# Down products of a pixel block's FFN as three rounded products each, with VectorE and GpSimd making the rests

## The diff under test

Each fp32 down product becomes three fp32r products: high weights by high gelu, low weights by high gelu, high weights by low gelu. The weights are split once, on VectorE. For the first half of an image ScalarE runs every gelu twice, once to fp32 and once to fp32r, and VectorE subtracts them. For the second half VectorE rounds the gelu by a copy, and GpSimd subtracts, after the power of the norm. TensorE makes the second half's down products one `refine` later, ahead of the next image's second hidden half, and the first half's after the second hidden half. The stores of the result are made by halves.

```diff
--- before.py
+++ after.py
@@ -200,6 +200,21 @@
         def act2(t, m):
 
             return probs[:, HB * t + m, :]
+
+        second_high = [q_stack[:, 1, i, :, :, :].rearrange("p a b f -> p (a b f)") for i in range(2)]
+        second_low = [k_stack[:, 2, 1, 0:HALF], k_stack[:, 2, 1, HALF:2 * HALF], q_high[:, HALF:2 * HALF],
+                      q_low[:, HALF:2 * HALF]]
+
+        def act2_high(t, m):
+
+            part = slice(HALF * (m % 2), HALF * (m % 2) + HALF)
+            return k_stack[:, 0, m // 2, part] if t == 0 else second_high[m // 2][:, part]
+
+        def act2_low(t, m):
+
+            return k_stack[:, 1, m // 2, HALF * (m % 2):HALF * (m % 2) + HALF] if t == 0 else second_low[m]
+
+        w2_high, w2_low = k_stack[:, 2, 0, 0:HIDDEN], k_stack[:, 2, 0, HIDDEN:2 * HIDDEN]
 
         averager = sb("averager", [128, 32])
         rms_in, rms_out, mean_eps, eps, neg_halves = (sb(name, [128, 16]) for name in (
@@ -279,9 +294,10 @@
         normed1_ready, normed2_ready = sem("normed1_ready"), sem("normed2_ready")
         act1_rounded, act1_split, normed2_rounded, normed2_split = (
             sem("act1_rounded"), sem("act1_split"), sem("normed2_rounded"), sem("normed2_split"))
+        act2_split, act2_rounded = [sem("act2_split0"), sem("act2_split1")], sem("act2_rounded")
         conv_ready, conv_taken, hidden_ready, act2_ready, ffn_ready, result_ready, result_out = (
             sem("conv_ready"), sem("conv_taken"), sem("hidden_ready"), sem("act2_ready"), sem("ffn_ready"),
-            sem("result_ready"), sem("result_out"))
+            sem("result_ready"), [sem("result_out0"), sem("result_out1")])
 
         def run(eng, slot, lead_in, refine, project_last=lambda: None):
             for b in range(-2, IMAGES - 1):
@@ -638,9 +654,16 @@
                 if part == 3:
                     normalise(IMAGES - 1)
 
+            def rests_of_second_gelu(c):
+                for m in range(HB):
+                    pool.wait_ge(act2_rounded, c * HB + m + 1)
+                    nc.gpsimd.tensor_tensor(out=act2_low(1, m), in0=act2(1, m), in1=act2_high(1, m).bitcast(fp32),
+                                            op=ALU.subtract).then_inc(act2_split[1], 1)
+
             def refine(c):
                 if norms(c):
                     inverse_rms(CHAINS + c)
+                rests_of_second_gelu(c)
 
             def project_last():
                 for t in range(NT):
@@ -912,10 +935,12 @@
             def down(c, t):
                 at_least(pe, result_ready, c * NT + t)
                 for m in range(HB):
-                    pe.wait_ge(act2_ready, c * (NT * HB) + (t * HB + m + 1))
-                    at = 128 * m
-                    mm = nc.tensor.matmul(psum[:, OUT_BANK, :], w2[:, at:at + 128], act2(t, m),
-                                          start=(m == 0), stop=(m == HB - 1))
+                    pe.wait_ge(act2_split[t], c * HB + m + 1)
+                    features = slice(128 * m, 128 * m + 128)
+                    out, first, last = psum[:, OUT_BANK, :], m == 0, m == HB - 1
+                    nc.tensor.matmul(out, w2_high[:, features], act2_high(t, m), start=first, stop=False)
+                    nc.tensor.matmul(out, w2_low[:, features], act2_high(t, m), start=False, stop=False)
+                    mm = nc.tensor.matmul(out, w2_high[:, features], act2_low(t, m), start=False, stop=last)
                 mm.then_inc(ffn_ready, 1)
 
             def sum_squares(first, second, out):
@@ -958,8 +983,8 @@
                     sums_of(0)
                     pe.wait_ge(acc_taken, UNITS * NT)
                     pe.wait_ge(ffn_weights_in, 48)
+                    pe.wait_ge(weights_split, 3)
                     down(0, 0)
-                    down(0, 1)
                     return
                 if c == 1:
                     pe.wait_ge(proj_taken, IMAGES * NT)
@@ -969,9 +994,9 @@
                 hidden(c, 0)
                 if norms(c):
                     sums_of(c)
+                down(c - 1, 1)
+                hidden(c, 1)
                 down(c, 0)
-                hidden(c, 1)
-                down(c, 1)
 
             def project_last():
                 b = IMAGES - 1
@@ -987,6 +1012,7 @@
             nc.tensor.matmul(misc[:, 0:1], wp[:, :], params[:, V_B:V_B + 1], start=True, stop=True).then_inc(bias_ready, 1)
             pe.wait_ge(bias_taken, 1)
             run(pe, slot, lead_in, refine, project_last)
+            down(IMAGES - 1, 1)
 
 
         @block.scalar
@@ -1077,13 +1103,18 @@
                     act.wait_ge(hidden_ready, c * (NT * HB) + (t * HB + m + 1))
                     if m == 0:
                         at_least(act, ffn_ready, c * NT + (t - 1))
-                    nc.scalar.activation(act2(t, m), psum[:, HIDDEN_BANKS[m], :], ACT.Gelu,
-                                         bias=params[:, FFN_B1 + m:FFN_B1 + m + 1]).then_inc(act2_ready, 1)
-
-            def store(c):
-                act.wait_ge(result_ready, c * NT + NT)
+                    gelu = nc.scalar.activation(act2(t, m), psum[:, HIDDEN_BANKS[m], :], ACT.Gelu,
+                                                bias=params[:, FFN_B1 + m:FFN_B1 + m + 1])
+                    if t == 0:
+                        gelu = nc.scalar.activation(act2_high(0, m), psum[:, HIDDEN_BANKS[m], :], ACT.Gelu,
+                                                    bias=params[:, FFN_B1 + m:FFN_B1 + m + 1])
+                    gelu.then_inc(act2_ready, 1)
+
+            def store(c, t):
+                act.wait_ge(result_ready, c * NT + t + 1)
                 settled(act, ffn_weights_in, 16)
-                act.dma_start(d["out"][one(c)].squeeze(0), result).then_inc(result_out, 16)
+                act.dma_start(d["out"][one(c)].squeeze(0)[:, HALF * t:HALF * t + HALF],
+                              result[:, HALF * t:HALF * t + HALF]).then_inc(result_out[t], 16)
 
             def activate(n):
 
@@ -1122,12 +1153,14 @@
                     square_behind(0)
                 else:
                     square_in_front(c)
-                    store(c - 1)
+                    store(c - 1, 0)
                     square_behind(c)
                     gelu_hidden(c, 0)
                     if has_image(c + FIRST - 1):
                         activate(c + FIRST - 1)
                 gelu_hidden(c, 1)
+                if c > 0:
+                    store(c - 1, 1)
                 if c == 0:
                     activate(FIRST - 1)
                 if has_image(c + CONV - 1):
@@ -1148,8 +1181,10 @@
                                  bias=params[:, PROJ_B:PROJ_B + 1]).then_inc(bias_taken, 1)
             act.wait_ge(bias_taken, 1)
             run(act, slot, lead_in, refine, project_last)
-            store(IMAGES - 1)
-            act.wait_ge(result_out, 16 * IMAGES)
+            store(IMAGES - 1, 0)
+            store(IMAGES - 1, 1)
+            act.wait_ge(result_out[0], 16 * IMAGES)
+            act.wait_ge(result_out[1], 16 * IMAGES)
 
 
         @block.vector
@@ -1323,6 +1358,7 @@
                     square_of(0, square1)
                     square_of(1, square2)
                 if part == 2:
+                    split_weights(3, w2, w2_high, w2_low)
                     take_sums(2)
                     norm_in_front(2)
                     norm_behind(0)
@@ -1346,17 +1382,30 @@
                 if c == 0:
                     take_sums(CHAINS)
                     dve.wait_ge(scores_ready, UNITS * TILES)
-                output_half(c, 0)
+                rests_of_first_gelu(c)
+                if c > 0:
+                    output_half(c - 1, 1)
                 if has_image(c + FIRST - 1):
                     activate(c + FIRST - 1)
                 if has_image(c + CONV - 1):
                     norm_behind_rest(c + CONV - 1)
-                output_half(c, 1)
+                round_second_gelu(c)
+                output_half(c, 0)
+
+            def round_second_gelu(c):
+                for m in range(HB):
+                    dve.wait_ge(act2_ready, c * (NT * HB) + HB + m + 1)
+                    nc.vector.tensor_copy(act2_high(1, m), act2(1, m)).then_inc(act2_rounded, 1)
+
+            def rests_of_first_gelu(c):
+                for m in range(HB):
+                    dve.wait_ge(act2_ready, c * (NT * HB) + m + 1)
+                    nc.vector.tensor_tensor(out=act2_low(0, m), in0=act2(0, m), in1=act2_high(0, m).bitcast(fp32),
+                                            op=ALU.subtract).then_inc(act2_split[0], 1)
 
             def output_half(c, t):
                 dve.wait_ge(ffn_ready, c * NT + t + 1)
-                if t == 0:
-                    at_least(dve, result_out, c * 16)
+                at_least(dve, result_out[t], c * 16)
                 nc.vector.scalar_tensor_tensor(out=result[:, HALF * t:HALF * t + HALF], in0=psum[:, OUT_BANK, :],
                                                scalar=params[:, FFN_B2:FFN_B2 + 1], in1=image_of_x(c, HALF * t, HALF),
```

(1 more changed line is left out.)

## What the kernel has to compute

```python
h = gelu(rmsnorm2d(x, norm1_w))
x = x + conv1x1(h, conv_w, conv_b)          # 128 -> 128
h = rmsnorm2d(x, norm2_w)
h = gelu(conv1x1(h, ffn_w1, ffn_b1))        # 128 -> 512, "hidden"
x = x + conv1x1(h, ffn_w2, ffn_b2)          # 512 -> 128, "down"
return x
```

## The kernel as it stood

| what | value |
|---|---|
| time, median of 3 runs | 1641.73 us (1641.14 to 1643.22) |
| time of the profiled execution | 1642.38 us |
| its span, first to last instruction | 1640.1 us |
| granted TensorE clock, mean | 0.986 |
| busy over the span: PE / VectorE (DVE) / ScalarE (ACT) / GpSimd (POOL) | 1603.1 / 1441.1 / 1340.7 / 339.6 us |
| chain that ended last, from 1450 us on: down / hidden and convolution / sums | 48.1% / 44.3% / 5.8% |
| ScalarE pass over a 128x1024 tile: gelu, gelu to fp32r, rounded copy, square | 1.060, 1.043, 1.036, 1.062 us |
| VectorE: convolution or output plus residual, 128x512 | 0.751 us |
| VectorE: norm of an image in front / behind, 128x1024 | 1.376 / 1.280 us |
| VectorE idle for the sums of squares, per image | 50.8 us in 16 = 3.2 us |

### Its profile

How to read it: one execution, slowest core, us unless ns; L and a number is a source line. 1 busy time by engine, 2 the same in 40 slices (tenths; PEclk the granted TensorE clock), 3 DMA queues, 4 the chain that set the end, 5 groups by cost and what they waited for, 6 DMA issues and landing times.

```text
span 1640.1 us, 29742 instructions
## 1 busy us (share of the span) xinstructions
PE 1603.1 (98%) x10626; PEld 673.6 (41%) x10626; DVE 1441.1 (88%) x2416; ACT 1340.7 (82%) x2479; POOL 339.6 (21%) x413
## 2 busy tenths in 40 slices
PE   6999999999999999999999999999999998899999
PEld 3333333333333333333333333333434333455555
DVE  6999999999999999999999999999999993455552
ACT  1488888889888888898888898888898887576664
POOL 4102121211111212121212111211111131322230
PEclk8799999999999999999999999999999998999999
DMA  6233433333333333333333333333333321333321
GB/s 117 34 47 60 61 60 61 60 61 60 61 61 61 60 61 60 61 60 60 61 61 60 61 60 61 47 61 48 61 47 61 47 63 30 90 110 117 109 94 70
DMA packets 58610, 105.91 MB, mean 65 GB/s; under 512 B 32864, under 2 KB 33632, under 8 KB 58464
## 3 DMA queue, kind: packets, MB, share of 16 engines
q1 hardware_dynamic: 56064, 95.38, 34.1%
q10 hardware_dynamic: 2400, 8.65, 1.4%
HBM read 34.48 MB, written 9.05 MB: 27 GB/s over the span
## 4 chain that ended last, share of the span: by engine, by line
PE 91%; DVE 4%; SPq 2%; DMA 1%; issue 1%; ACT 0%; POOL 0%; DVEq 0%; ACTq 0%; POOLq 0%
PE psum L790 30%; PE psum L774 20%; PE psum L756 17%; PE psum L917 7%; PE psum L676 4%; DVE maxes L1182 3%; PE psum L888 2%; PE psum L890 2%; PE psum L889 2%; PE psum L668 2%; PE psum L711 2%; SPq L391 2%; PE psum L925 1%; PE psum L752 1%; DMA q_stack<-rows 1%
## 5 line engine op out<-in xcount | busy, mean ns | idle before, releaser
L1182 DVE TENSOR_REDUCE maxes<-psum 128x1 f32<-128x512 f32 x2048 | 1257.6, 681 | 43.9 <-PE psum L756 27.8
L1070 ACT ACTIVATE probs<-psum 128x512 f32<-128x512 f32 x2048 | 1076.4, 599 | 141.3 <-PE psum L774 127.7
L774 PE MATMUL psum<-q_stack,k_stack 64*128 64x512 f32 x2048 | 687.5, 437 | 3.7 <-DMA q_stack<-rows 2.2
L756 PE MATMUL psum<-k_stack,q_stack 62*128 62x512 f32 x2024 | 684.5, 437 | 0.7
L790 PE MATMUL psum<-probs,values 128*32 128x512 f32 (+1 forms) x5120 | 574.0, 520 | 0.0
L774 PEld LDWEIGHTS psum<-q_stack,k_stack 64*128 64x128 f32 x2048 | 330.4, 185 | 314.3 <-ACT probs L1070 270.3
L756 PEld LDWEIGHTS psum<-k_stack,q_stack 62*128 62x128 f32 x2024 | 330.3, 186 | 250.5 <-DVE maxes L1182 224.0
L790 PEld LDWEIGHTS psum<-probs,values 128*32 128x32 f32 x5120 | 101.0, 108 | 194.6 <-issue 189.6
L513 POOL CAST parts<-neg_max 128x16 fp32r<-128x16 f32 x64 | 12.6, 196 | 540.0 <-DVE neg_max L1161 540.0
L917 PE MATMUL psum<-probs,first_weights 128*128 128x512 f32 x256 | 116.6, 598 | 0.9 <-DVE raw L1360 0.9
L1080 ACT ACTIVATE probs<-psum,params_sb 128x512 f32<-128x512 f32 x128 | 81.9, 685 | 20.7 <-PE psum L890 14.6
(11 more groups left out here) (103 smaller groups left out, 998.2 us busy)
## 6 DMA issues: line engine op xcount, KB each, us to landing
k_stack<-k_high SPq DMA_DIRECT2D x128, 128.0 KB, 5.2
q_stack<-q_high SPq DMA_DIRECT2D x128, 128.0 KB, 4.0
values<-inv_rms_rows SPq DMA_DIRECT2D x32, 512.0 KB, 4.9
x_sb<-in_x SPq DMA_DIRECT2D x16, 512.0 KB, 7.7
q_stack<-q_low SPq DMA_DIRECT2D x64, 128.0 KB, 6.3
q_stack<-rows SPq DMA_DIRECT2D x512, 2.0 KB
attn<-raw SPq DMA_DIRECT2D x128, 64.0 KB, 2.3
inv_den<-inv_den_rows SPq DMA_DIRECT2D x128, 64.0 KB, 2.3
```

The source lines that it names most:

```text
L756: nc.tensor.matmul(bank_of(max_place[tile]), q_stack[used, place, p, chunk % 4, chunk // 4, :], k_stack[used, place, p, HALF * key_half:HA ...
L774: nc.tensor.matmul(psum[:, tile % BANKS, :], k_stack[used, place, p, 128 * chunk:128 * chunk + 128], q_stack[used, place, p, :, t, :], sta ...
L1070: nc.scalar.activation(probs[:, tile % PROBS, :], psum[:, tile % BANKS, :], ACT.Exp, scale=SCALE).then_inc(probs_ready, 1)
L1182: nc.vector.tensor_reduce(maxes[:, chunk // 4, j, 4 * p + chunk % 4, key_half:key_half + 1], bank_of(max_place[max_tile(u, s, k)]), axis=A ...
```

## Measured

Change in run time: +2.6%.

The changed kernel took 1684.09 us (median of 4, 1681.84 to 1684.71) against 1641.43 us for the kernel before on the same chips: 1.0255 times as long, 95% interval 1.0241 to 1.0270. The profiled execution took 1684.56 us, its span is 1682.4 us, 42.3 us more than before.

A forecast was written before the change was run, and what follows sets the result against it. The prediction took a ring of ScalarE and VectorE work, closing once per image, as the bound: 34 us for twelve full images, about 4 for the first, last two and end, 6 for contention, together +44 us: 1686 us, range 1670 to 1708.

The forecast's parts named there:

- That TensorE would gain, and that it would not help: FFN part: on TensorE an image would need 13.4 us instead of 14.9, but the other engines pay more than that.
- The ring: FFN part, once per image: ScalarE's and VectorE's steps wait for each other in turn, 17.7 us with hand-overs, so TensorE waits.
- Its size: Work per image in the ring, without overlap: 5.2 us on VectorE and 12.4 us on ScalarE, 17.6 us.
- The contention: FFN part: VectorE's copies and GpSimd's passes delay each other, 6 us in all, an estimate.
- The first image, the last two and the end: Loss outside twelve full images: about 4 us; at the end GpSimd's last rests and one down half precede the store.

## Review

### Why the prediction was right

**Main cause.** The changed kernel is 2.55% slower (1684.1 against 1641.4 us) because VectorE's rounding copies (fp32 gelu to its rounded high part) and GpSimd's subtractions (which make the low part) run at the same moment and take turns, and because these copies stand in a ring of ScalarE and VectorE work that every image has to go round. A rounding copy that falls into a GpSimd pass takes 1.51 us instead of 0.42, and the four copies of an image hold VectorE for 3.54 us instead of 1.34. With one wait moved, so that GpSimd starts behind the fourth copy, and all the work kept, the kernel took 1654.1 us: 30 of the 42.7 us were gone. That is still 0.8% above the kernel before. With the copies moved behind the convolution steps instead, and GpSimd's work kept, it took 1672.8 us, only 11 us less: there the copies were still slow (0.96 us in the mean), and VectorE's norms now ran into GpSimd's last pass.

**That TensorE would gain, and that it would not help: right.** The forecast was that two down halves of 3.63 and 3.43 us become 2.8 us each, and that the other engines pay more. A down half did take 2.87 us where the granted clock stayed at 1.00 (1492.90 to 1495.77 us). With the change TensorE stands still for 2.5 to 3.2 us per image. With one more of its products per down block taken away the kernel took 1679.9 us, 4 us less: TensorE is no longer what limits it. With the four copies taken out of the ring (moved behind the convolution steps) and GpSimd's rests left out the time per image fell to 14.4 to 14.7 us, below the 14.91 us of before, and the kernel took 1637.2 us, 0.19% less than the kernel before beside it (1639.9 us). There the gain on TensorE shows, but not in the size that the forecast gave it, 13.4 us per image: no run reached that, and what holds this one at 14.4 us was not worked out.

**The ring: right in its members.** It was read from the order of the steps: ScalarE's rounded copy, then VectorE's rest, four roundings, output half and convolution, then ScalarE's square, twelve block gelus, the convolution's gelus and the next rounded copy. The timeline has exactly this hand-over: the copy ends at 1519.50 us and the rest begins at 1519.53; the convolution ends at 1526.26 and the square begins at 1526.30. The forecast was 17.7 us per image; it is 17.6 to 18.2 behind the first.

**Its size: right in sum, by luck, as two errors cancel.** The ring's work was put at 17.6 us without any contention: 12.4 us on ScalarE and 5.2 on VectorE. Without contention it is 15.44 us, as the run with GpSimd behind the four copies shows: 10.8 on ScalarE, 4.5 on VectorE and 0.1 for hand-overs. The durations were means of records, and a record overlaps its successor on the same engine: gelus over 128x512 are recorded with 0.69 us and follow each other every 0.57 us, copies of 0.42 us follow every 0.34 us. So this step was 2.2 us per image too high: 34 us of loss were forecast from it, and without contention the ring loses 7.1 us. With that size and the forecast's own 6 us for contention and 4 for the ends, the sum would have been some 17 us, an estimate, and the time 1659 us, outside the range and only 1% slower.

**The contention: named, and sized far too low.** The forecast gave VectorE's copies and GpSimd's passes 6 us in all. In the thirteen intervals (from ScalarE's square of one convolved image to its square of the next) it is (17.79 - 15.57) x 13 = 29 us: two of the four copies each lose 1.1 us to a GpSimd pass, 2.2 us per image, which is what an interval lost (17.62 less 15.44 us, with the granted clock at 1.00 in both). The trace of the kernel before could have told this (start us, us, engine, line, operation):

```profile
1349.12 2.87 POOL L588 TENSOR_TENSOR hid<-x_sb 128x1024 f32<-128x1024 f32 x1
...
1350.16 1.91 DVE L1255 CAST wconv_high<-wconv 128x128 fp32r<-128x128 f32 x1
...
1352.32 0.42 DVE L1255 CAST q_high<-q_full 128x512 fp32r<-128x512 f32 x1
```

A 128x128 rounding copy that started during a GpSimd pass took 1.91 us and ended 0.08 us after the pass; a copy four times as large took 0.42 us right behind it, with GpSimd idle.

**The whole account** of the 42.3 us between the profiled executions, by these intervals:

| part | us | from |
|---|---|---|
| copies and GpSimd's passes taking turns, 13 intervals | 28.8 | 17.79 with the change less 15.57 with GpSimd behind the four copies; some 2 us of it go with the lower granted clock |
| the ring without that, 13 intervals | 7.1 | 15.57 less 15.02 before |
| the end, from the last square on | 7.8 | 49.0 less 41.2 |
| the start | -1.4 | 1402.2 less 1403.6 |

The first image, the last two and the end were put at about 4 us; what lies outside the thirteen intervals is 6.4. With GpSimd behind the four copies the end is 48.2 us, with GpSimd's subtractions left out 41.5: there little of a next image is left to cover GpSimd's four passes of 1.3 us, and with GpSimd behind the copies the chain that ended last goes through them in the last images.

**TensorE's lower clock: a small part that the forecast did not have.** Behind the first interval, the five of 17.6 us had a granted clock of 1.00 throughout; the seven of 17.8 to 18.2 us each had some 3 to 4 us at the lower level. There a down half took 4.4 us instead of 2.9 (1510.52 to 1514.95 us), and the gelus of the second half came every 0.68 us, at the pace of TensorE's hidden products, instead of every 0.57. With one product less per down block, eight intervals with such a stretch took 17.6 us. So the lower clock costs about 0.3 us in an interval, some 2 us in all.

**What stays open.** Why the clock fell after seven of TensorE's pauses and not after four others of the same length was not found.

### What to carry to other kernels

When work is moved to engines with idle time, follow each new step to the one that waits for it and back: a ring that closes once per iteration sets the pace, whatever the busy shares are (VectorE was busy for only 110.5 of 140 us). GpSimd and VectorE are not two free engines when both go through SBUF: give GpSimd a window in which VectorE reads PSUM, here by moving one wait, which gave back 30 of 42.7 us. For a sum over passes back to back take the distance of their starts from the timeline and not the mean of their records.

### What the runs showed of the hardware

- A VectorE copy 128x512 from fp32 to fp32r, SBUF to SBUF, takes 0.42 us alone and 1.51 us where a GpSimd subtraction of the same size is running; it ends 0.28 us after that pass. GpSimd's pass goes from 1.29 to 1.42 us. VectorE steps with one input in PSUM (0.74 us) and GpSimd's passes did not slow each other.
- Taking turns is not only for copies: with the roundings moved behind the convolution, VectorE's two norms over 128x1024, with two inputs in SBUF, went from 1.28 to means of 1.77 and 2.24 us, and GpSimd's last pass from 1.26 to 2.17 us. By the Trainium skill, "SBUF — State Buffer", section "Who interferes with whom", a VectorE instruction with two SBUF inputs contends with a GpSimd instruction that reads SBUF; by that rule these norms and passes hold each other up, and the trace agrees.
- TensorE's granted clock was 1.00 from 1450 to 1590 us before, with no pause, and 0.95 with the change. From 1438 us on it fell only after TensorE had stood still and gone on, and not each time: of the eleven pauses between 1438 and 1617 us, of 2.5 to 3.2 us, seven were followed by a fall and four were not. The length does not tell them apart: after 3.19 us of pause, up to 1491.90 us, it stayed at 1.00, and after 2.82 us, up to 1527.46 us, it fell. The products then took 0.43 us instead of 0.23, the lower of the two levels (1.2 against 2.4 GHz), and from 1532 us to the next pause it was 1.00 again. Windows of the changed kernel (us, busy of PE, PEld, DVE, ACT, POOL with counts, PEclk, DMA share, GB/s):

```profile
1488.72:1491.90 3.18, 0.00 (x0) 0.03 (x1) 1.99 (x4) 1.15 (x2) 2.36 (x2) 1.00 0.60 237
1491.90:1495.00 3.10, 3.10 (x17) 1.92 (x18) 1.97 (x3) 3.10 (x6) 0.00 (x0) 1.00 0.01 1
...
1524.64:1527.46 2.82, 0.00 (x1) 0.04 (x2) 1.63 (x3) 1.16 (x2) 2.00 (x2) 1.00 0.41 160
1527.46:1530.50 3.04, 3.04 (x12) 1.62 (x13) 1.64 (x2) 3.04 (x6) 0.00 (x0) 0.60 0.00 0
1530.50:1532.00 1.50, 1.50 (x6) 1.13 (x6) 1.50 (x3) 1.50 (x4) 0.00 (x0) 0.66 0.03 3
1532.00:1536.00 4.00, 4.00 (x19) 3.34 (x18) 4.00 (x6) 4.00 (x6) 2.71 (x2) 1.00 0.01 1
```

  With GpSimd's subtractions left out TensorE stood still for only 1.0 us ahead of the sums of squares and for 0.6 us later in each image, and the granted clock was 1.00 from 1450 to 1590 us.
